# The context products between the two groups of scores in an attention unit

## The diff under test

In each step PE issues the context products after the first group of scores and ahead of the second group. They were issued after both. Everything else stays in place.

```diff
                     if not tail:
                         scores(b, par, s, 0)
+                    if lagged(b, s, 2, first, tail):
+                        context(bb, par if s >= 2 else 1 - par, u)
                     if not tail:
                         scores(b, par, s, 1)
-                    if lagged(b, s, 2, first, tail):
-                        context(bb, par if s >= 2 else 1 - par, u)
                     if lagged(b, s, 2, first, tail):
                         denominators(bb, u)
```

## The program it belongs to

```python
scores = jnp.einsum('bhnd,bhjcd->bhnjc', q, kc) / jnp.sqrt(jnp.asarray(Dh, dtype=q.dtype))
scores = jnp.clip(scores, -10.0, 10.0)
mask = adj_matrix.reshape(N, Nc, CHUNK)[None, None]
scores = jnp.where(mask == 0, jnp.asarray(-10.0, scores.dtype), scores)
attn = jax.nn.softmax(scores, axis=-1)          # within each chunk of 128 keys
ctx = jnp.einsum('bhnjc,bhjcd->bhnd', attn, vc)
...
out = ctx @ Wo.T + bo
out = out + x
...
out = (out - mu) * jax.lax.rsqrt(var + EPS) * gamma + beta
```

## Where the time went without the edit

| what | value |
|---|---|
| time, median of 3 runs | 1032.21 us (1030.24 to 1035.22) |
| profiled execution | 1031.25 us |
| its span | 1029.2 us |
| PE busy in the span | 853.9 us (83%) |
| DVE busy | 722.3 us (70%) |
| ACT busy | 647.2 us (63%) |
| POOL busy | 610.0 us (59%) |
| PE busy from 60 to 560 us | 446.94 of 500 us |
| DVE, ACT, POOL busy from 60 to 560 us | 402.80, 375.37, 313.09 us |
| granted PE clock from 60 to 560 us | 0.98 |
| matmuls of scores from 100 to 560 us | 376 (four for each unit, so 94 units) |

### Its profile

One profiled execution on the slowest core, in us unless ns is written; L12 is line 12 of the kernel. 1 busy time (PEld: TensorE's weight loads), 2 busy tenths in 40 slices (PEclk: granted clock), 3 DMA queues, 4 the chain that ended last, 5 costly groups with the idle time before them and its releaser, 6 DMA issues. The chain is left out here.

```text
span 1029.2 us, 23280 instructions
## 1 busy us (share of the span) xinstructions
PE 853.9 (83%) x6326; PEld 560.7 (54%) x6326; DVE 722.3 (70%) x1891; ACT 647.2 (63%) x1306; POOL 610.0 (59%) x635
## 2 busy tenths in 40 slices
PE   2169999989889889789889899863199999899996
PEld 1024445434435434334344443342199999899996
DVE  2157888798698698598788778852466777576764
ACT  3358698677677777767768756721065566556653
POOL 2303375358668658747857857677554555465554
PEclk9669999999999999999999999975599999999999
DMA  5863303404404404402411420251454343333331
GB/s 168 204 136 82 83 22 83 103 27 116 126 22 121 126 22 121 128 23 73 121 56 50 130 69 32 72 172 56 124 131 125 104 110 89 97 103 110 97 110 34
DMA packets 82127, 97.14 MB, mean 94 GB/s; under 512 B 14639, under 2 KB 65466, under 8 KB 82000
## 3 DMA queue, kind: packets, MB, share of 16 engines
q1 hardware_dynamic: 70512, 71.66, 27.6%
q0 software_dynamic: 10048, 22.18, 6.7%
q10 hardware_dynamic: 1440, 1.78, 0.6%
HBM read 40.90 MB, written 25.98 MB: 65 GB/s over the span
## 5 line engine op out<-in xcount | busy, mean ns | idle before, releaser
L648 DVE SCALAR_TENSOR_TENSOR probs<-ps_s,cap 128x1024 f32<-128x1024 f32 x256 | 304.3, 1214 | 70.6 <-PE ps_s L413 46.6
L499 ACT ACTIVATE probs<-probs 128x1024 f32<-128x1024 f32 x256 | 262.5, 1052 | 69.7 <-DVE probs L648 68.5
L1157 ACT ACTIVATE hidT<-ps_h,b_now 128x128 f32<-128x128 f32 x568 | 162.3, 369 | 111.8 <-PE ps_h L1117 70.7
L413 PE MATMUL ps_s<-q_stack,k_stack 128*128 128x512 f32 x512 | 168.1, 445 | 49.8 <-DMA k_stack<-ctx_n 28.5
L896 POOL TENSOR_TENSOR ctx_n<-ctx_n,prod 128x512 f32<-128x512 f32 x112 | 145.1, 1295 | 44.6 <-DVE prod L670 40.1
L1117 PE MATMUL ps_h<-xT,w_now 128*128 128x128 f32 x1136 | 151.8, 277 | 3.8 <-DVE xT L1176 3.8
L1127 PE MATMUL ps_y<-probs,hidT 128*128 x1136 | 151.2, 276 | 0.1
L1117 PEld LDWEIGHTS ps_h<-xT,w_now 128*128 128x128 f32 x1136 | 139.8, 194 | 4.0 <-DVE xT L1176 4.0
L423 PE MATMUL ps_c<-probs,v_sb 128*32 128x512 f32 x1024 | 141.3, 625 | 0.5 <-ACT ctx_sb L505 0.5
L432 PE MATMUL ps_d<-probs,place 128*32 128x512 f32 x1024 | 135.2, 600 | 7.1 <-ACT den_sb L511 7.1
L1127 PEld LDWEIGHTS ps_y<-probs,hidT 128*128 128x128 f32 x1136 | 138.7, 193 | 0.7 <-issue 0.6
(11 more groups left out here) (136 smaller groups left out, 1034.8 us busy)
## 6 DMA issues: line engine op xcount, KB each, us to landing
q_stack<-part SPq DMA_DIRECT2D x128, 128.0 KB
k_stack<-part SPq DMA_DIRECT2D x112, 128.0 KB
rows<-sorted_scratch SPq DMA_DIRECT2D x71, 129.0 KB, 2.1
rows<-sorted_scratch SPq DMA_DIRECT2D x71, 65.0 KB, 1.9
rows<-mid_scratch SPq DMA_DIRECT2D x71, 64.0 KB, 2.2
x_in<-x_dram SPq DMA_DIRECT2D x8, 512.0 KB, 4.0
x_res<-x_dram SPq DMA_DIRECT2D x8, 512.0 KB, 5.1
xy<-adjT_dram SPq DMA_DIRECT2D x6, 512.0 KB, 4.1
```

The costliest lines, as they stand in the source:

```text
L413: last = pe.matmul(ps_s[hp][:, n, :], k_stack[par][:, h, j * P:(j + 1) * P], q_stack[par][:, h, half * NQ:(half + 1) * NQ], start=True, st ...
L499: act.activation(buf, buf, ACT.Exp).then_inc(probs_ready, 1)
L648: dve.scalar_tensor_tensor(out=probs[:, u % RING, 2 * hp:2 * hp + 2, :], in0=ps_s[hp][:, :, :], scalar=-CLIP, in1=c, op0=ALU.max, op1=ALU. ...
L1157: act.activation(hidT[:, n % 2, m, :], ps_h[n % 2][m // 2][:, m % 2 * P:m % 2 * P + P], ACT.Gelu, bias=b1_now[:, n % 4, m:m + 1]).then_inc ...
```

## Timing with the edit

The edit cost 1.5% of the run time.

The changed kernel took 1048.6 us (median of 4 runs, 1044.02 to 1051.64) against 1032.02 us for the kernel before in the same runs: a ratio of 1.0153, 95% interval 1.0105 to 1.0202, so 16.6 us slower. The profiled execution after is the fastest of the four (1044.02 us).

The account below looks back on a forecast made before the run. In-order TensorE (PE), busy 446.94 of 500 us in attention, was taken as the bound. Joins of 31 us less 11.6 and 4 us of waits gave 15, taken as 13: 1045 us, range 1026 to 1064.

Parts of the forecast that it names:

- the joins: PE's attention units: one added step each way between full-array and column-tiled products, about 0.30 us x 128 = 38 us, or 24.
- the step to tiled work: On PE, from full-array scores to the column-tiled context: about 0.21 us more per unit, perhaps only 0.1.
- the step back: On PE, from column-tiled products back to full-array ones: about 0.09 us more per unit.
- The filled wait for the clip: Second scores on PE reach their wait for DVE's clip 0.9 us later, context filling it: about 11.6 us back.
- The gain from ACT's earlier context copy: ACT copies the context half a microsecond earlier, so PE waits less for normalised rows: about 4 us of 12.8 back.
- added time that disappears in other waits: Some added PE time is hidden in remaining waits: the sum of 15 us is taken as 13.
- The rival: Joins on PE pipelined and almost free, filled waits stay: some 12 us faster, 1020 us; faster by over 0.5% given 0.22.
- Later second scores: DVE gets the second scores later and idles between its two clips where nothing lies between them; no size given.

## Afterwards

### Why the prediction came out in its range, and what it mis-sized

**The main cause.** The change is slower because it makes TensorE (PE), the busiest engine of the attention stage, change twice more per unit between full-width (128x128) and column-tiled (128x32) products. A unit in which PE did not wait went from 2.96 to 3.30 us, about 43 us for 128 units, and 16.6 us of that showed in the time. With the context made a full-width product, the same two orders took 1029.74 and 1030.27 us, and units without waits were equally long. With the tiled products left as they were, units without waits were only 0.05 and 0.03 us longer (medians) in two orders that part the scores but add no change of form (context and denominators both between the groups, or the transposes between them; waits of their own made both slower in total, 1062.27 and 1053.13 us), and 0.35 us longer with the context ahead of both groups, which adds the two changes and keeps the scores together. So the cost lies in the added changes of form; without them the order of the change cost nothing measurable.

**Direction and size.** The forecast was 1045 us, slower, between 1026 and 1064; the measured time is 1048.6. The forecast named the joins as the cost and a PE that is hardly ever free as the reason that they show. Both held: from 60 to 560 us PE was busy 446.94 us before and 463.48 us after.

**The cost of the joins was sized too small.** The prediction put the step to tiled work at 0.21 us and the step back at 0.09, 0.30 us per unit, and then took 31 us, the middle between 24 and 38. The traces give 0.337 us and 43 us. By medians, the first scores took 0.641 in place of 0.545 us to what follows and the second scores 0.664 in place of 0.560: 0.20 us together, close to the 0.21. The context took 0.996 in place of 0.883 us to what follows and the denominators 0.997 in place of 0.973 to the transposes: 0.137 us together, where the way back had been put at 0.09. The rest of the gap to 43 us is the choice of 31 in place of 38.

**The filled wait for the clip: right in size, but not a gain of the order.** The prediction took back 11.6 us from the second scores' wait for DVE. That wait fell from 11.9 to 0.4 us (with the first scores' part from 15.0 to 3.4), just that much. But with a full-width context in both orders, the order of the change took the wait of both groups from 14.7 to 4.8 us and raised the denominators' wait for ACT from 7.8 to 19.7 us, and the time stayed. So the order fills the clip's wait, and by itself only moves it. In the changed kernel the denominators' wait is only 8.1 us. A likely reason is that a unit that lasts 0.34 us longer leaves more time for ACT; no run separates this.

**The gain from ACT's earlier context copy did not come.** The prediction took back 4 us of PE's wait for the normalised rows. It was 26.2 us over the span before and is 26.2 us after. What sets its length was not tried.

**What hid the rest was mis-sized.** The prediction left 2 us for added time that disappears in other waits. PE's idle time between the first and the last unit fell from 65.2 to 45.3 us, 19.9 us, of which the clip's wait is 11.6; a wait of the value projection for ACT (6.0 us before, none after) and idle time put down to issue (5.9 to 2.9 us) are most of the rest. The first to the last unit took 608.2 us before and 619.6 after, 11.4 us more: 43 less 19.9 less 11.4 leaves some 12 us that these rows don't place. About 4 us of them fit the clock: from 560 to 650 us its mean was 0.96 of the full 2.4 GHz before, so partly at the lower level of 1.2 GHz, and 1.00 after (0.04 x 90 us, an estimate). Some 7 us lie in the 39 units in which PE stood idle for 0.3 us or more in either trace: apart from the idle time, PE took only 6.2 us more in them, not 39 x 0.337 = 13.1. Idle time is counted from modelled ends, so these waits may have hidden more than the idle time shows; this was not tested. By luck the too small cost and the too small relief partly cancelled, which is why the total is nearer than its terms.

**The rival.** The prediction's rival was that the joins would cost almost nothing and the filled waits remain, for 1020 us. The first half was wrong by the 0.337 us per unit. The second half was wrong too: with a full-width context, where the order adds no join, filling the clip's wait gave nothing back (1029.74 and 1030.27 us).

**Later second scores.** The prediction named, and did not price, that DVE gets the second scores later. DVE's idle time before the clip grew from 70.6 to 85.8 us and ACT's before the exponentials from 69.7 to 102.2 us, but in the changed kernel PE's waits for what the two make of it grew by only 1.9 us (DVE's reciprocals 9.5 to 9.9, DVE's scaled context 5.5 to 6.0, ACT's copy of the denominators 7.1 to 8.1). It can matter: with the denominators moved between the groups too, which adds no change of form, PE's wait for ACT to empty the denominators' bank rose from 7.1 to 37.0 us and the kernel took 1062.27 us. Whether the earlier denominators or ACT's later copy did more of that was not separated.

The Trainium skill says, in "TensorEngine Tiling (Array Packing)", section Key Properties, that changing the tiling mode drains TensorE. The trace agrees in so far as the two added changes cost 0.34 us, while full-width transposes between the two groups of scores started as soon after the first scores as the second scores did before (0.55 us). That the time goes into a drain is not shown by a row.

### What to carry to other kernels

When PE bounds a stage, count the changes between full-width and column-tiled products in its order, as the shape column of the timeline shows them, and keep work of one form together: here a pair of such changes cost 0.34 us (median) where PE did not wait, while the same reordering with a full-width context cost 0.00 us. A wait that is filled by reordering is a gain only if the next wait downstream does not grow; compare all of the engine's waits, not the one that was aimed at. Four reorderings of this unit, each of which nearly removed the clip's wait, were all slower than the order before.

### What the runs showed of the hardware that was not expected

In these traces weights are loaded ahead of the first product of a group only where the form stays the same. These are weight loads of the changed kernel (PEld) from 412 to 416 us, with the idle time of PEld before them in brackets; "issue" means that PEld waited for nothing that the profile shows.

```profile
412.23 0.30 PEld L413 LDWEIGHTS ps_s<-q_stack,k_stack 128*128 128x128 f32 x2
412.89 0.16 PEld L423 LDWEIGHTS ps_c<-probs,v_sb 128*32 128x32 f32 x8 [0.36 <-issue]
413.89 0.30 PEld L413 LDWEIGHTS ps_s<-q_stack,k_stack 128*128 128x128 f32 x2 [0.84 <-issue]
414.55 0.16 PEld L432 LDWEIGHTS ps_d<-probs,place 128*32 128x32 f32 x8 [0.36 <-issue]
```

Behind the tiled context, the second scores' weights start to load only with the scores' first product (median 2 ns ahead of it), after PEld stood idle for 0.84 us. In the kernel before, behind the first scores, they started 227 ns ahead, and with the transposes between the groups 27 ns ahead. How much of the 0.337 us comes of this no run separates.

A pair of scores took 0.664 us to the next group behind tiled products and 0.560 us behind another pair of scores. Most of that difference is not due to the tiling, as behind full-width transposes a pair took 0.641 us. There it started early instead, 0.382 us after the transposes, where a piece of before started 0.492 us after them, so that a unit without waits was only 0.03 us longer.

Changing the number format at full width cost next to nothing: the program gives the scores' operands as fp32r and the transposes' as fp32, and these are the transposes between the groups with the 0.03 us.
